# A graph network on one core: the own products spread over the block loop, x transposed in fp32, the splits taken off GpSimd, blocks copied in four groups by two engines

### What does this kernel compute?

```python
def _layer(x, rows, cols, vals, W, b):               # vals = 1 / deg[rows]
    neigh = segment_sum(vals[:, None] * x[cols], rows, num_segments=N)
    return relu(concatenate([x, neigh], axis=1) @ W.T + b)

def _L0(x, rows, cols, W0, b0, W1, b1):
    return _layer(_layer(x, rows, cols, vals, W0, b0), rows, cols, vals, W1, b1)

def _L1(feat, W_self, W_neigh, src, dst):
    h_sparse = maxk(feat @ W_neigh, 32)              # the 32 largest of each row kept
    neigh = segment_sum(h_sparse[src], dst, num_segments=N) / maximum(deg(dst), 1)[:, None]
    return feat @ W_self + neigh

x = _layernorm(x + _L0(x, src, dst, ...))
x = _layernorm(x + _L1(x, W_self, W_neigh, src, dst))
```

### What does the change do?

- The own product of a tile is no longer done in the pass behind its slab. `OWN[t]` says which tiles' products a pass holds: none in passes 0 to 2, one or two in passes 3 to 10, one from there. A product is issued in two halves, in different places of the pass. The product of the last tile lies inside the last pass.
- x is transposed by TensorE in fp32, unscaled, with an fp32 identity. ScalarE scales it as it copies it to fp16 (the high part), and VectorE computes the low part from PSUM in one instruction (`own_low`).
- The weights' parts are made by ScalarE (`w_high`) and VectorE (`w_low`) in passes 1 to 4; GpSimd keeps only `split_a0`.
- The 25 transposed blocks of a pass come in groups of 5, 8, 5 and 7. ScalarE copies groups 0 and 2 (10 blocks), VectorE groups 1 and 3 (15 blocks).
- `quick_copy` writes the slab in the order block, window, so that a contiguous run is 30 or 35 elements, where it was 5. It reads PSUM in that order too.
- The two reductions over x, the bounds of the scales and some small steps are merged.

```diff
@@ -46,14 +46,16 @@
 SETS = [(0, 7), (7, 13), (13, 19), (19, 25)]
 FILLS = len(SETS)
 SHIFTS = [64, 32, 16, 8]
-XC = [0, 9, 17, 25]
+XC = [0, 13, 25]
+OWN = {0: [], 1: [], 2: [], 3: [0], 4: [1], 5: [2], 6: [3, 4], 7: [5], 8: [6, 7], 9: [8], 10: [9, 10],
+       **{t: [t] for t in range(11, NT)}}
 PACK = 128
 KEY = NT * W
 B0W = 13
 EQ, EG = 4, CH // 4
 YS = 2.0 ** 10
 NSC = 8
-NST = 12
+NST = 16
 PC = P + 1
 REG = NT * PC
 HELD = 8
@@ -63,8 +65,8 @@
 EPS = 1e-5
 NEG = -3.0e38
 ROUND = 12582912.0
-TG = [7, 6, 6, 6]
-TG0 = [0, 7, 13, 19]
+TG = [5, 8, 5, 7]
+TG0 = [0, 5, 13, 18]
 DG = [(0, 9), (9, 17), (17, 25)]
 
 F32, F16, I32 = mybir.dt.float32, mybir.dt.float16, mybir.dt.int32
...
@@ -238,6 +238,7 @@
         bank = [pair[i // 2][:, 4 * (i % 2):4 * (i % 2) + 4, :].rearrange("p w c -> p (w c)") for i in range(4)]
         bank += [ctx.enter_context(nc.psum_tensor(f"bank{i}", [128, 512], F32)) for i in range(4, 8)]
         tr16 = [bank[4 + i][:, :].bitcast(F16).rearrange("p (k c) -> p k c", c=128) for i in range(2)]
+        xp = bank[7][:, 0:2 * P].rearrange("p (c n) -> p c n", c=2)
         tp = [bank[i][:, 0:4 * P].rearrange("p (c n) -> p c n", c=4) for i in (5, 6, 7)]
         agg, dense = bank[0:3], bank[3:5]
         out3 = [bank[i] for i in (7, 2, 0, 1, 5, 6, 3, 4)]
...
@@ -288,6 +289,16 @@
             sem("n3_done"), sem("n3_read"), sem("var3"), sem("sd3"), sem("o_ready"), sem("o_stored"))
         dve_step, act_step, pool_step = sem("dve_step"), sem("act_step"), sem("pool_step")
 
+        def halves(i):
+
+            if i < 4:
+                l, h = divmod(i, 2)
+                out = (w0_parts, w_parts[0])[l][:, h].rearrange("p q (a f) -> p q a f", a=2)
+                return out[:, 0], out[:, 1], w_t[l][:, h::2, :], scales[:, 3 + l:4 + l]
+            at = (i - 4) * F
+            out = w_parts[1][:, :, :, at:at + F]
+            return out[:, :, 0, :], out[:, :, 1, :], (ws_nat, wn_nat)[i - 4][:, :, :], scales[:, 1 + i:2 + i]
+
         def home(T):
 
             return (T + 1) % NT
...
@@ -318,15 +329,14 @@
                 sp.dma_start(own_dram[t], own[:, t % 2, 0:F]).then_inc(own_stored[t % 2], 16)
 
             for t in range(NT):
+                for o in OWN[t]:
+                    store_own(o)
                 store_slab(t)
-                if t:
-                    store_own(t - 1)
-                if t == HELD - 3:
-                    sp.wait_ge(w_split, 2)
+                if t == HELD - 2:
+                    sp.wait_ge(w_split, 6)
                     for l in range(2):
                         sp.dma_start(wparts_dram[l], w_parts[l][:, :, :, :].rearrange("p h q f -> p (h q f)")
                                      ).then_inc(w_stored, 16)
-            store_own(NT - 1)
 
 
             sp.wait_ge(w_stored, 32)
...
@@ -466,37 +478,12 @@
                 w_eye = ws_nat[:, c, c * 128:(c + 1) * 128]
                 nc.gpsimd.tensor_tensor(w_eye, w_eye, identf[:, :], ALU.add).then_inc(eye_added, 1)
 
-            pool.wait_ge(scale_ready, 1)
-            pool.wait_ge(wt_copied, 4)
-            steps = [2]
+            steps = [3]
 
             def step(ins):
                 steps[0] += 1
                 ins.then_inc(pool_step, 1)
                 pool.wait_ge(pool_step, steps[0])
-
-            def split(out_hi, out_lo, scaled, given, by, done, n):
-
-                nc.gpsimd.tensor_tensor(scaled, given, by, ALU.mult).then_inc(pool_step, 1)
-                nc.gpsimd.tensor_tensor(out_hi, given, by, ALU.mult).then_inc(pool_step, 1)
-                steps[0] += 2
-                pool.wait_ge(pool_step, steps[0])
-                nc.gpsimd.tensor_tensor(out_lo, scaled, out_hi, ALU.subtract).then_inc(done, 1)
-                pool.wait_ge(done, n)
-
-            def split_w(w, parts, scale, done, n):
-
-                for h in range(2):
-                    by = scales[:, scale:scale + 1].rearrange("p (a o) -> p a o", o=1).broadcast_to([128, 2, F])
-                    out = parts[:, h].rearrange("p q (a f) -> p q a f", a=2)
-                    split(out[:, 0], out[:, 1], w_scaled[:, h, :].rearrange("p (a f) -> p a f", a=2), w[:, h::2, :],
-                          by, done, n + h)
-
-            def split_x(t):
-                if t > 1:
-                    pool.wait_ge(own_tp, t - 1)
-                split(xparts[t % 2][:, 0:F], xparts[t % 2][:, F:2 * F], xscaled[:, :], xs32[:, t, :],
-                      scales[0:P, 0:1].broadcast_to([P, F]), x_split, t + 1)
 
             def split_a0(t):
 
@@ -507,20 +494,8 @@
                 nc.gpsimd.tensor_tensor(xs[:, t, F:2 * F], a0, xs[:, t, 0:F], ALU.subtract).then_inc(a0_split, 1)
 
             pool.sem_inc(a0_split, 2)
-            split_x(0)
-            split_w(w_t[0], w0_parts, 3, w0_split, 1)
-            split_x(1)
-            split_w(w_t[1], w_parts[0], 4, w_split, 1)
-            pool.wait_ge(eye_added, 2)
-            for i, w in enumerate((ws_nat, wn_nat)):
-                by = scales[:, 5 + i:6 + i].rearrange("p (a o) -> p a o", o=1).broadcast_to([128, 2, F])
-                out = w_parts[1][:, :, :, i * F:(i + 1) * F]
-                split(out[:, :, 0, :], out[:, :, 1, :], w_scaled[:, :, 0:F], w[:, :, :], by, w_split, 3 + i)
-            for t in range(2, NT):
-                split_x(t)
-                split_a0(t - 2)
-            split_a0(NT - 2)
-            split_a0(NT - 1)
+            for t in range(NT):
+                split_a0(t)
 
 
             pool.wait_ge(tr_done, 4 * NT)
...
@@ -720,16 +696,14 @@
 
 
             def bound_parts():
-                dve.wait_ge(stat_ready, 3)
-                v.tensor_reduce(stat[0:P, 0:1], xmax[:, 0:3], X, ALU.max).then_inc(stat_ready, 1)
                 dve.wait_ge(b_loaded, 16)
-                v.tensor_reduce(stat[:, 3:5], bcol[:, :].rearrange("p (h o) -> p h o", o=1), X, ALU.max,
+                v.tensor_reduce(stat[:, 14:16], bcol[:, :].rearrange("p (h o) -> p h o", o=1), X, ALU.max,
                                 apply_absolute_value=True).then_inc(stat_ready, 1)
                 dve.wait_ge(wn_loaded, 16)
-                v.tensor_reduce(stat[:, 5:7], wn_nat[:, :, :], X, ALU.max, apply_absolute_value=True
+                v.tensor_reduce(stat[:, 12:14], wn_nat[:, :, :], X, ALU.max, apply_absolute_value=True
                                 ).then_inc(stat_ready, 1)
                 dve.wait_ge(eye_added, 2)
-                v.tensor_reduce(stat[:, 7:9], ws_nat[:, :, :], X, ALU.max, apply_absolute_value=True
+                v.tensor_reduce(stat[:, 10:12], ws_nat[:, :, :], X, ALU.max, apply_absolute_value=True
                                 ).then_inc(stat_ready, 1)
 
             def bound_rows():
...
-                for at, a, b in ((0, 0, 0), (3, 1, 2), (4, 10, 11), (5, 7, 8), (6, 5, 6)):
-                    v.tensor_tensor(bound[:, at:at + 1], sv[:, 0, a:a + 1], sv[:, 0, b:b + 1], ALU.max).then_inc(bound_step, 1)
-                    count[0] += 1
-                step(v.tensor_tensor(sw[:, 1:2], sv[:, 0, 3:4], sv[:, 0, 4:5], ALU.max))
-                step(v.tensor_tensor(sw[:, 2:3], bound[:, 0:1], bound[:, 3:4], ALU.mult))
-                step(v.tensor_tensor(bound[:, 1:2], sw[:, 2:3], sw[:, 1:2], ALU.add))
+                step(v.tensor_tensor(bound[:, :], sv[:, 0, 0::2], sv[:, 0, 1::2], ALU.max))
+                step(v.scalar_tensor_tensor(bound[:, 1:2], bound[:, 0:1], bound[:, 3:4], bound[:, 7:8], ALU.mult, ALU.add))
                 step(v.tensor_tensor(bound[:, 7:8], bound[:, 1:2], bound[:, 4:5], ALU.mult))
...
@@ -764,9 +734,11 @@
                 step(v.tensor_copy(srow[:, 0:NSC], sbits[:, 0:NSC].bitcast(F32)))
                 v.tensor_scalar(srow[:, NSC:2 * NSC], svi[:, 0:NSC].bitcast(F32), 2.0 ** -14, None, ALU.mult).then_inc(scale_row, 1)
 
-            def scales_out():
+            def clear_tr():
                 for b in (bank[4], bank[5]):
                     v.memset(b[:, :], 0.0).then_inc(tr_cleared, 1)
+
+            def scales_out():
                 dve.wait_ge(scale_psum, 1)
                 v.tensor_copy(scales[:, :], bank[6][:, 32:32 + 2 * NSC]).then_inc(scale_ready, 1)
                 dve.wait_ge(scale_ready, 1)
@@ -775,9 +747,20 @@
                 v.tensor_scalar(unscale[:, 2:4], scales[:, NSC + 5:NSC + 7], 1.0 / YS, None, ALU.mult
                                 ).then_inc(unscale_ready, 1)
                 dve.wait_ge(unscale_ready, 2)
-                for at, a, b in ((4, 0, 1), (5, 1, 7), (6, 3, 2)):
-                    v.tensor_tensor(unscale[:, at:at + 1], unscale[:, a:a + 1], scales[:, b:b + 1], ALU.mult
-                                    ).then_inc(unscale_ready, 1)
+                v.tensor_tensor(unscale[:, 4:6], unscale[:, 0:2], scales[:, 1:NSC:6], ALU.mult).then_inc(unscale_ready, 1)
+                v.tensor_tensor(unscale[:, 6:7], unscale[:, 3:4], scales[:, 2:3], ALU.mult).then_inc(unscale_ready, 1)
+
+            def w_low(i):
+
+                dve.wait_ge(w_hi, i + 1)
```

(209 more changed lines are left out.)

12 lines of the change are left out of this document (5 added, 7 removed).

### What did one profiled run look like?

The page is one execution under the profiler, slowest core; times in us unless marked ns, Lnnn a source line. Parts: engine busy times, 40 slices in busy tenths (PEclk is TensorE's granted clock), DMA queues, the critical chain, the costliest instruction groups (busy, mean ns, idle before and its releaser), DMA issues.

```text
span 749.8 us, 11481 instructions
## 1 busy us (share of the span) xinstructions
PE 643.7 (86%) x4048; PEld 348.3 (46%) x4049; DVE 542.5 (72%) x1235; ACT 333.0 (44%) x597; POOL 370.2 (49%) x379
## 2 busy tenths in 40 slices
PE   2635388777778499999999999999999989999996
PEld 2624376666654144444444444444444434444443
DVE  7686499999982788888888446887787762744343
ACT  2122398888873377667676423333333320100000
POOL 2008999999985888888888122223223210000000
PEclk9955799999998599999999999999999989999999
DMA  9301346545553011010111155555555523320000
GB/s 229 48 3 45 92 146 203 149 146 147 160 159 84 14 35 38 32 42 29 42 30 40 28 148 178 169 157 176 176 165 160 172 55 106 111 80 21 28 22 27
DMA packets 39831, 72.99 MB, mean 97 GB/s; under 512 B 3609, under 2 KB 32496, under 8 KB 39770
## 3 DMA queue, kind: packets, MB, share of 16 engines
q1 hardware_dynamic: 39770, 72.20, 33.2%
HBM read 38.81 MB, written 33.38 MB: 96 GB/s over the span
## 4 chain that ended last, share of the span: by engine, by line
PE 54%; DVE 29%; POOL 5%; DMA 5%; issue 3%; ACT 2%; SPq 1%; DVEq 0%; POOLq 0%; ACTq 0%
PE pair L1453 27%; DVE hots L791 12%; PE bank L1541 9%; PE pair L1541 9%; DVE ct L797 5%; PE bank L1362 5%; PE pair L1362 3%; DMA xs<-in_x_dram 3%; DVE tree L868 2%; DVE tree L867 1%; PE bank L1368 1%; POOL w_scaled L480 1%; POOL w_parts L484 1%; POOL w_parts L481 1%; DMA own_in<-own_dram 1%
## 5 line engine op out<-in xcount | busy, mean ns | idle before, releaser
L1453 PE MATMUL pair<-xs,ct 125*128 125x512 f16 x625 | 146.5, 386 | 0.0
L1453 PE MATMUL pair<-a,ct 125*128 125x512 f16 x625 | 142.8, 379 | 0.0
L1059 ACT ACTIVATE slab<-pair 125x875 f16<-125x875 f32 (+1 forms) x100 | 105.3, 1090 | 48.3 <-PE pair L1331 42.9
L791 DVE TENSOR_TENSOR hots<-iota,jobs 128x1792 f16<-128x1792 f16 (+1 forms) x100 | 112.1, 1124 | 1.5 <-issue 1.5
L1453 PEld LDWEIGHTS pair<-xs,ct 125*128 125x128 f16 x625 | 61.7, 101 | 69.7 <-issue 3.6
L1453 PEld LDWEIGHTS pair<-a,ct 125*128 125x128 f16 x625 | 61.0, 99 | 68.1
L1158 ACT ACTIVATE a<-ct 125x1000 f16<-125x1000 f16 (+1 forms) x75 | 80.2, 1069 | 9.5 <-POOL tr_sb L549 8.6
L563 POOL TENSOR_TENSOR part<-t,part 125x256 f16<-125x256 f32 x25 | 16.7, 670 | 118.7 <-ACT part L1198 118.7
L1354 PE MATMUL bank<-ident,slab 125*128 125x125 f16 x625 | 53.2, 225 | 25.1 <-DVE ct L797 23.2
L1541 PE MATMUL bank<-xs,ct 125*128 125x512 f16 (+1 forms) x325 | 71.5, 379 | 0.0
L797 DVE COPY ct<-bank 125x882 f16<-125x882 f16 (+1 forms) x100 | 55.4, 556 | 20.2 <-PE bank L1354 20.2
(11 more groups left out here) (196 smaller groups left out, 1087.8 us busy)
## 6 DMA issues: line engine op xcount, KB each, us to landing
c_dram<-slab SPq DMA_DIRECT2D x25, 683.6 KB
ct<-c_dram SPq DMA_DIRECT2D x25, 683.6 KB
own_in<-own_dram SPq DMA_DIRECT2D x50, 125.0 KB
own_dram<-own SPq DMA_DIRECT2D x25, 125.0 KB
own_dram<-own_st SPq DMA_DIRECT2D x25, 125.0 KB
x_in<-in_x_dram SPq DMA_DIRECT2D x25, 125.0 KB
z_dram<-z_st SPq DMA_DIRECT2D x25, 125.0 KB
a<-z_dram SPq DMA_DIRECT2D x5, 625.0 KB
```

The costliest lines, as they stand in the source:

```text
L791: v.tensor_tensor(hots[k][:, :, :, :].rearrange("p w g (a d) -> p (w g) a d", d=2), iota, job, ALU.is_equal).then_inc(win_hot, 1)
L1059: a.activation(slab3[t % 2][:, :, lo * QW:hi * QW].rearrange("p b (w d) -> p w b d", d=QW), pair[f % 2][0:P, 0:n, 0:QKEY].rearrange("p w ( ...
L1453: ins = mm(agg[k % 3][0:lhs.shape[1], :], lhs, parts[l][:, t, :], start=t == 0, stop=t == NT - 1, skip_group_check=True)
```

### How fast was the old version?

| | before |
|---|---|
| median of 3 runs | 751.52 us (750.69 to 753.83) |
| the profiled execution | 751.57 us, its span 749.8 us |
| busy: PE / DVE / ACT / POOL | 643.7 / 542.5 / 333.0 / 370.2 us |
| granted TensorE clock, mean | 0.944 |

### What did the forecast say?

The prediction took the block stage as bound by GpSimd, then VectorE, with ScalarE the limit after the change. Minus 6 us in the loop and minus 4.5 behind it made minus 10.5: 741 us, range 729 to 753.

### Faster or slower?

Faster: a run takes 3.3% less time than it did.

| | before | after |
|---|---|---|
| median | 751.33 us (750.69 to 753.83, 4 runs) | 726.51 us (724.37 to 729.73, 4 runs) |
| span of the profiled execution | 749.8 us | 725.1 us |
| granted TensorE clock, mean | 0.944 | 0.966 |

The ratio is 0.9667, with a 95% interval from 0.9625 to 0.971: about 25 us less.

A forecast was written before the change was run, and what follows sets the result against it.

The forecast's parts named there:

- The stall: Block loop, 58 to 97 us: GpSimd's splits hold the chain, 13 hots in 39 us; about 19 us go.
- 4.5 us less: Behind the loop: the own product and its store no longer come last, 233.0 to 228.5 us, minus 4.5 us.
- the time of a block on ScalarE: Block loop: ScalarE becomes the limit at 6.1 to 6.9 us a block; last slab copy at 217 us, minus 6.
- the weights and waits: ScalarE in the loop, beyond its 25 blocks: 4 us of weight high parts and 5 us of waits.
- the 0.2 us beyond the per-element rate: Slab copy on ScalarE: some 0.2 us above the x_t row's rate; if all goes, 6.1 us a block.
- VectorE's block: Block loop: four hots, two copies of 0.54 to 0.60 us and a low part of about 0.45 us, 5.6 us.
- The feared case: Block loop: slab copy no shorter or slower, ScalarE over 7 us a block, 756 us; chance of slower 0.08.

### Why the kernel became 3.3% faster, and why the forecast of 741 us was short of it

**The main cause: GpSimd's splits of the weights had stalled the block loop.** Before, GpSimd split x and all weights into fp16 parts. The pieces of the weights took 1.0 to 1.9 us each and lay in front of x's, and the own products waited for both. From 58 to 97 us GpSimd was busy 36.8 of 39 us and only 13 sets of one-hot tiles were made; after the change, 27. With these weight splits alone moved to ScalarE and VectorE, the old kernel took 735.8 us (ratio 0.9815, 0.9783 to 0.9847), 14 of the 25 us. Its loop, from the first hot set to the end of the last slab copy, took 160.6 us where it had taken 175.5: 14.9 us less. The stall was named in the forecast, and its removal was priced at 19 us. Part of the rest is the work that moved, six low parts of 0.8 to 1.0 us each on VectorE. That step held in kind.

**The second part: a shorter block, 5.67 us for 6.02.** The loop of the new kernel took 156.6 us, 4.0 us less than that of the old one without weight splits on GpSimd, whose blocks took 6.00 us from pass 12 on. These 4.0 us come from the order of the slab copy and from sharing the copies of transposed blocks between two engines: with both undone in the new kernel these blocks took 5.98 us and the loop 165.7 us, 9.2 us more than the new kernel and 5.1 us more than the old one without weight splits on GpSimd. So the rest of the change, x's splits taken off GpSimd and the own products put off and spread, made the loop longer in passes 1 to 11 and the blocks behind them no shorter.

**The third part: behind the loop, 5.7 us.** From the end of the last slab copy to the load of the bias it was 10.6 us and is 4.8. The forecast said 4.5 us less. With the last tile's own product alone put behind the last transposes again, it is 7.8 us, though the last pass is then 0.9 us shorter.

The loop began 0.5 us earlier in the profiled execution after, and 0.4 us are given back behind the load of the bias: 14.9 + 4.0 + 0.5 + 5.7 - 0.4 = 24.7 us, the difference of the spans. Pieces of this size are read from one execution of each kernel; in three of them with the same work ahead of the loop, it began at 46.9, 47.3 and 48.8 us.

**The step that failed is the time of a block on ScalarE.** The forecast summed ScalarE's instructions (four slab copies, two copies of transposed blocks, own copy, high part) to 6.1 to 6.9 us a block, called ScalarE the limit, and so put the end of the last slab copy at 217 us (210 to 230), with 25 blocks of 6.4 us. It came at 203.4 us, and that is nearly the whole miss of 14.5 us; the rest lies behind the loop. The block took 5.67 us, which makes 18 us in 25 blocks. The other terms gave some of it back: ScalarE's copies began at 51.7 us and not at 48.5, and beyond 25 blocks of 5.67 us the loop took 9.9 us, where 9 were set down for the weights and waits. Three things were wrong in the block.

- *The slab copy.* The forecast gave 6.9 us with its time unchanged and 6.1 us if the 0.2 us beyond the per-element rate all went, and took a value between. It all went: 1059 to 837 ns. With the order alone changed in the old kernel it was 822 ns, so the order is what did it. The Trainium skill (SBUF — State Buffer, "Door 1: The DMA port swizzle") states that SBUF has 16-byte lines and that each access crossing to a new one pays. The old copy wrote runs of 5 fp16 elements, 10 bytes, the new one 60 or 70; the shorter copy agrees with that, though no run here tried a length between. The same paragraph gives PSUM 8-byte lines and warns of non-contiguous access by matmuls. Here ScalarE reads PSUM in pieces of 5 fp32 elements and takes 837 ns for 750 elements, 1.12 ns each, where its copy of 630 transposed fp16 elements, read in pieces of 126, takes 713 ns, 1.13 each: no cost of the short pieces shows.
- *A sum of means is not an engine's busy time.* With the measured means, a block sums to 3 x 0.84 + 0.95 + 2 x 0.71 + 0.69 + 0.47 = 6.05 us, which is more than the whole block. From 140 to 180 us ScalarE was busy 36.16 of 40 us, 5.1 us a block. The spans of neighbouring instructions overlap:

```profile
149.68 0.69 ACT L1090 ACTIVATE own<-bank,unscale 125x512 f32<-125x512 f32 x1 [0.55 <-PE bank L1399]
150.26 0.47 ACT L1083 ACTIVATE x_t<-bank,scales 128x250 f16<-128x250 f32 x1
150.62 0.82 ACT L1072 ACTIVATE slab<-pair 125x750 f16<-125x750 f32 x1
```

  This is the timeline of ScalarE in the new kernel (start us, us). The own copy began at 149.68 and lasted to 150.37, but the next instruction began at 150.26; that one ended at 150.73, and the next began at 150.62. Each pair overlaps by 0.11 us. The Trainium skill (ScalarE: Activation LUTs, "What ACT_TABLE_LOAD costs") gives back-to-back ones an overlap of about 93 ns, and 0.11 us is near it. With eight of them in a block that is 0.9 us, the difference between 6.05 and 5.1. The kernel before showed it already: from 100 to 222 us its four groups of ScalarE summed to 116.7 us (66.7 + 23.7 + 13.8 + 12.5), and ScalarE was busy 103.6.
- *ScalarE is not the limit.* The forecast had priced VectorE's block at 5.6 us, and dismissed it for the larger figure of ScalarE. From 140 to 180 us VectorE was busy 39.57 of 40 us, 5.6 us of each block of 5.67, and ScalarE 5.1. With all copies of transposed blocks put back on VectorE, which takes 1.4 us a block from ScalarE, the kernel became slower, 733.3 us (ratio 0.9803, 0.9771 to 0.9835), with VectorE busy 40.00 of 40 us and a block of 5.98 us. The last 0.06 us of the 5.67 are VectorE's wait for ScalarE's high part, by a ring of waits over three engines: own copy 0.69, high part 0.37, low part 0.48, two hot sets 2.15, copy of transposed blocks 0.54, eight transposes 0.60, half a product 0.67, and 0.17 us between them, 5.67 us. With VectorE so nearly full, no run parts the ring from VectorE's own work as what paces the block.

**What held.** VectorE did bound the old loop once the stall was over, and ScalarE did not: the slab copy, shortened alone from 1.06 to 0.82 us in the old kernel, left the time at 750.6 us (ratio 1.0012, 0.9995 to 1.0029) with VectorE busy 40.00 of 40 us. The feared case, a slab copy that gets no shorter, is not a slowdown either: with the old order back the new kernel took 733.4 us (ratio 0.9787, 0.9755 to 0.9819), with ScalarE full, since a full ScalarE still needs only 5.8 us for a pass with one own product. And the order of the copy and the sharing of the blocks need one another: undone alone they cost 9 and 10 us by the ratios, undone together (736.6 us, ratio 0.983, 0.9806 to 0.9854) about 12.

**What stays open.** From pass 12 on a block took 6.02 us before and 5.98 us with the order and the sharing undone, so taking x's splits off GpSimd, with a low part given to VectorE for them, was worth next to nothing there; what it cost or gave in passes 1 to 11, apart from the spreading of the own products, was not tried. In the kernel with the old order, the loss in pass 8 is not divided between its two own products and its wait for the store of the weights.

### What carries over to other kernels?

Price an engine's block from its busy time in a stretch, not from the sum of the means of its instructions: on a busy engine the spans overlap, and here the sum was 0.9 us in 6 too long. Do it for every engine before naming the limit: a sum that was too long for one engine hid that another was nearly full. Look for the stretch with a stall before the steady pace: one of 39 us at the start was worth 15 us, and all that was done to the 25 blocks 4 us. A copy's order was worth nothing while another engine was full, and 6 to 9 us once the loads were level, so test such parts with the others in place.

### What did the runs show of the hardware that was not expected?

- GpSimd's instructions were twice as long while VectorE was full. Before, a scaling of x by GpSimd (125 x 256) took 0.613 us in the stall between 58 and 97 us, while VectorE was busy 22.8 of 39 us, and 1.33 to 1.38 us in the steady loop, when VectorE was full:

```profile
L480 POOL TENSOR_TENSOR xscaled<-xs,scales 125x256 f32<-125x256 f32 x4 | 2.5, 613 | 30.9 <-DVE scales L771 30.7
...
L480 POOL TENSOR_TENSOR xscaled<-xs,scales 125x256 f32<-125x256 f32 x20 | 26.6, 1328 | 0.0
```

  (The group between 58 and 97 us, and the one between 100 and 222 us.) VectorE pays too: a hot set of 1536 elements took 1.114 us before and 0.989 us in the kernel with all copies on VectorE, whose VectorE is as full but whose GpSimd no longer splits x. The Trainium skill (SBUF — State Buffer, "Who interferes with whom") has a VectorE instruction with two SBUF inputs, as the hot sets are, contend with a GpSimd instruction that reads SBUF for a shared pair of ports. That both became longer agrees with it.
- The granted clock of TensorE between 58 and 97 us was 0.65 before, with 19.4 us of TensorE work, 0.78 with the weight splits off GpSimd (30.8 us) and 0.96 after (30.0 us): of its levels of 1.2 and 2.4 GHz it was at the lower one for most of the stretch before and for little of it after.
- A full ScalarE lengthens the spans of its instructions. The slab copy of 750 elements took 1059 ns before, 1046 ns in the new kernel with the old order and all transposed blocks copied by VectorE, and 1232 ns in it with the old order alone, where ScalarE was busy 40.00 of 40 us; the own copy went from 686 to 828 ns in that kernel. In the chain the same copies advance by far less (0.52 us for the own copy). From 140 to 180 us the spans of ScalarE's instructions in that kernel sum to 62.5 us in 40: 28 slab copies, 14 copies of transposed blocks, 7 own copies and 7 high parts.
